# Another order of the work behind the last sort, with an earlier batch's experts on the score banks and three banks for the last attention

**Profile.** How to read it: one execution, slowest core, us unless ns; L and a number is a source line. 1 busy time by engine, 2 the same in 40 slices (tenths; PEclk the granted TensorE clock), 3 DMA queues, 4 the chain that set the end, 5 groups by cost and what they waited for, 6 DMA issues and landing times. The chain is left out here.

```text
span 837.2 us, 12778 instructions
## 1 busy us (share of the span) xinstructions
PE 613.8 (73%) x3776; PEld 354.9 (42%) x3781; DVE 622.1 (74%) x2537; ACT 374.3 (45%) x817; POOL 403.5 (48%) x555
## 2 busy tenths in 40 slices
PE   3472199359875997689778977897649876699585
PEld 1230044125443643464356435643436344365264
DVE  7499678995895789888996899688948898321232
ACT  2200037215732585257534753476315742576443
POOL 4200024221467635974488447844756249744223
PEclk9955559756989999999999998999989999999777
DMA  6320000210230003200330023002300020030020
GB/s 178 102 89 0 0 28 2 83 47 14 87 121 8 16 27 130 84 18 26 112 103 17 27 102 113 17 14 102 114 1 16 14 102 0 16 114 1 0 114 13
DMA packets 41626, 45.51 MB, mean 54 GB/s; under 512 B 4560, under 2 KB 39504, under 8 KB 39504
## 3 DMA queue, kind: packets, MB, share of 16 engines
q1 hardware_dynamic: 41552, 44.65, 16.0%
HBM read 23.14 MB, written 2.23 MB: 30 GB/s over the span
## 5 line engine op out<-in xcount | busy, mean ns | idle before, releaser
L993 DVE MAX8 top<-s_ps 128x8 f32<-128x64 f32 (+4 forms) x1920 | 312.8, 237 | 75.4 <-PE s_ps L728 73.8
L909 ACT ACTIVATE p_t<-t_ps 128x512 f32<-128x512 f32 x320 | 181.1, 596 | 85.8 <-PE t_ps L774 81.2
L726 PE MATMUL s_ps<-k_st,q_st 72*128 72x128 bf16 (+3 forms) x512 | 152.5, 339 | 31.2 <-DVE top L993 15.7
L637 POOL TENSOR_SCALAR_AFFINE_SELECT p_t<-p_t 128x512 f32<-128x512 f32 x128 | 98.2, 781 | 148.5 <-ACT p_t L909 143.4
L774 PE MATMUL t_ps<-q_st,k_st 75*128 75x384 bf16 (+3 forms) x512 | 123.5, 316 | 13.3 <-ACT p_t L909 10.5
L680 POOL TENSOR_TENSOR hid<-hid,gate 128x256 f32<-128x256 f32 x128 | 109.9, 859 | 44.0 <-DVE hid L1175 23.7
L666 POOL TENSOR_TENSOR hid<-silu,lin 128x256 f32<-128x256 f32 x108 | 100.5, 931 | 43.5 <-ACT lin L937 42.8
L728 PE MATMUL s_ps<-mask_q,ident 128*128 128x128 bf16 x512 | 114.4, 241 | 0.0
L787 PE MATMUL y_ps<-p_t,v_pad 128*32 128x512 f32 (+3 forms) x1024 | 95.4, 471 | 18.5 <-POOL p_t L637 18.4
L726 PEld LDWEIGHTS s_ps<-k_st,q_st 72*128 72x128 bf16 x512 | 52.7, 104 | 120.6 <-DVE top L993 83.2
L844 PE MATMUL t_ps<-hid,wd 128*128 128x256 f32 x216 | 71.9, 415 | 41.8 <-POOL hid L680 41.1
(11 more groups left out here) (143 smaller groups left out, 996.5 us busy)
## 6 DMA issues: line engine op xcount, KB each, us to landing
gate<-gates_t SPq DMA_DIRECT2D x16, 1024.0 KB, 5.6
q_st<-parts SPq DMA_DIRECT2D x72, 128.0 KB
k_st<-parts SPq DMA_DIRECT2D x72, 128.0 KB
x_in<-in_L_attn_x SPq DMA_DIRECT2D x8, 256.0 KB, 2.8
x_res<-in_L_attn_x SPq DMA_DIRECT2D x8, 256.0 KB, 3.0
out<-f_summed SPq DMA_DIRECT2D x8, 256.0 KB, 2.2
wu<-in_L_ffn_w SPq DMA_DIRECT2D x1, 512.0 KB, 5.7
wv<-in_L_ffn_w SPq DMA_DIRECT2D x1, 512.0 KB, 6.6
```

Of the source, the lines that this page charges most:

```text
L637: last = nc.gpsimd.affine_select(out=on_diagonal, in_=on_diagonal, compare_op=ALU.is_ge, fill=0.0, base=0, pattern=[[0, 4], [1, P]], chann ...
L726: nc.tensor.matmul(bank[:, 0:w], q_st[p][0:KROWS, h * T + qt * P:h * T + qt * P + P], k_st[p][0:KROWS, h * T:h * T + w], start=True, stop= ...
L909: nc.scalar.activation(dst, src, ACT.Relu).then_inc(p_ready, 1)
L993: last = nc.vector.max(top[:, r, k, :], s_ps[(b.n * ROWSETS + r) % SBANKS][:, k:w:count])
```

**Timings so far.**

- time, median of 3 runs: 846.92 us (842.58 to 847.13)
- the profiled execution: 839.22 us, span 837.2 us
- PE (TensorE) busy: 613.8 us, 73%
- DVE (VectorE) busy: 622.1 us, 74%
- ACT (ScalarE) busy: 374.3 us, 45%
- POOL (GpSimd) busy: 403.5 us, 48%

**Task.**

```python
def sparsemax_lastdim(z):
    z_sorted = jnp.flip(jnp.sort(z, axis=-1), axis=-1)
    cs = jnp.cumsum(z_sorted, axis=-1)
    rho = jnp.arange(1, d + 1, dtype=z.dtype)
    k = jnp.maximum(jnp.sum(1.0 + rho * z_sorted > cs, axis=-1, keepdims=True), 1)
    tau = (jnp.take_along_axis(cs, k - 1, axis=-1) - 1.0) / k.astype(z.dtype)
    return jnp.maximum(z - tau, 0.0)
...
att = sparsemax_lastdim(jnp.where(causal, q @ k.T / math.sqrt(hd), -jnp.inf))
x = _layernorm(x + (att @ v) @ w_proj + b_proj)
scores = softmax(x @ router_w)
_, sel = jax.lax.top_k(scores + expert_bias, 2)
# swiglu(x, w1, w2, w3) = silu(x @ w1) * (x @ w3) @ w2
ffn = swiglu(x, sw1, sw2, sw3) + sum(score[sel] * swiglu(x, w1[sel], w2[sel], w3[sel]))
x = _layernorm(x + ffn)
```

**Modification.** The last three rounds of the general loop (from the one with the attention of batch 7 on) are replaced by a written-out list. The experts of batch 5 move to the score banks, so attention of batch 7 no longer has to wait for their output bank. Fourteen of their 20 steps stand ahead of that attention and six in it; five steps of batch 6 stand at its end, and the other 15 between the norm and routing of batch 7 and behind them. Attention of batch 7 uses three banks. The transposed input `x1_t` gets two buffers. The scratch tiles of the rarely taken threshold repair go into the sort's tiles.

```diff
--- before.py
+++ after.py
@@ -26,6 +26,9 @@
 HALF = T // 2
 TILES = 2 * NJ
 LAG = 2
+TAIL = B - 3
+LATE_EXPERTS = (1, 4, 7, 10, 13, 16)
+MORE_EXPERTS = (20, 26, 30, 33, 36)
 SLACK = -0.1
 EARLY = 2.2
 TAU_LATENCY = 8.1
@@ -194,13 +197,12 @@
     for _ in project(BATCHES[0]):
         pass
     add("load_stacks", BATCHES[0])
-    for s in range(-1, B + 2):
+    for s in range(-1, B - 1):
         c, b, f, o, p = known(s + 1), known(s), known(s - 1), known(s - 2), known(s + 2)
         order.scores_of(c)
 
-        if s != B:
-            expert = experts(o)
-        if o and s < B:
+        expert = experts(o)
+        if o:
             while order.pe < order.dve - EARLY and next(expert, True) is None:
                 pass
         add("count_short", b)
@@ -227,32 +229,18 @@
         add("copy_out", o)
         chosen, projected = choose(f), project(p)
         order.before_sort = chosen
-        if s == B - 1:
-
-            add("turn_out", o)
-            add("sum_out", o)
-            expert = experts(f)
-            for _ in range(12):
+        for n, _ in enumerate(attention(b)):
+            order.fill()
+            if n == 1:
+                add("turn_out", o)
+            elif n == 3:
+                add("sum_out", o)
+            elif n == 12:
+                add("scale_out", o)
+            if n > 6 and n % 5 == 0:
+                next(projected, None)
+            if n > 3:
                 next(chosen, None)
-            for n, _ in enumerate(attention(b)):
-                if n == 12:
-                    add("scale_out", o)
-                next(chosen, None)
-                if next(chosen, True):
-                    next(expert, None)
-        else:
-            for n, _ in enumerate(attention(b)):
-                order.fill()
-                if n == 1:
-                    add("turn_out", o)
-                elif n == 3:
-                    add("sum_out", o)
-                elif n == 12:
-                    add("scale_out", o)
-                if n > 6 and n % 5 == 0:
-                    next(projected, None)
-                if n > 3:
-                    next(chosen, None)
         for _ in projected:
             pass
         for _ in chosen:
@@ -261,6 +249,80 @@
         add("copy_y", b)
         add("project_y", b)
         add("load_stacks", p)
+
+    b, f, o = BATCHES[B - 1], BATCHES[B - 2], BATCHES[B - 3]
+    expert, chosen = experts(o), choose(f)
+    for _ in range(8):
+        next(expert)
+    add("residual", f)
+    add("count_short", b)
+    add("flags", b)
+    next(expert)
+    add("fix", b)
+    add("turn_tau", b)
+    add("scale_x1", f)
+    next(expert)
+    next(expert)
+    next(expert)
+    next(chosen)
+    next(expert)
+    next(expert)
+    add("pad_v", b)
+    add("load_residual", b)
+    add("bias_residual", b)
+    for n, _ in enumerate(attention(b)):
+        for _ in range(4):
+            next(chosen, None)
+        if n in LATE_EXPERTS:
+            next(expert, None)
+        if n == LATE_EXPERTS[-1]:
+            for _ in expert:
+                pass
+            add("copy_out", o)
+            expert = experts(f)
+        if n in MORE_EXPERTS:
+            next(expert)
+    add("copy_y", b)
+    add("project_y", b)
+    next(expert)
+    add("residual", b)
+    next(expert)
+    next(expert)
+    add("scale_x1", b)
+    add("turn_out", o)
+    add("sum_out", o)
+    chosen = choose(b)
+    for n in range(3):
+        next(expert)
+    next(chosen)
+    add("scale_out", o)
+    next(expert)
+    for _ in range(2):
+        next(chosen)
+    next(expert)
+    for n in range(22):
+        next(chosen, None)
+        if n in (8, 14, 20):
+            next(expert)
+    for _ in chosen:
+        pass
+    for _ in expert:
+        pass
+    add("copy_out", f)
+    add("turn_out", f)
+    expert = experts(b)
+    next(expert)
+    next(expert)
+    add("sum_out", f)
+    next(expert)
+    next(expert)
+    add("scale_out", f)
+    for _ in expert:
+        pass
+    add("copy_out", b)
+    add("turn_out", b)
+    add("sum_out", b)
+    add("scale_out", b)
     return order.items
 
 
@@ -337,8 +399,6 @@
         short_i = sb("short_i", [1, ROWSETS], I32)
         fix_tau = sb("fix_tau", [P, 1])
         fix_sum = sb("fix_sum", [P, 2])
-        fix_over = sb("fix_over", [P, T], BF16)
-        fix_over2 = sb("fix_over2", [P, T], BF16)
         fix_open = sb("fix_open", [P, 1], BF16)
         open_i = sb("open_i", [1, 1], I32)
         tau_t = sb("tau_t", [ROWSETS, P])
@@ -354,7 +414,7 @@
         rstd = sb("rstd", [P, QT])
 
         x1 = [sb(f"x1_{i}", [P, QT, C]) for i in range(3)]
-        x1_t = sb("x1_t", [P, T])
+        x1_t = [sb(f"x1_t{i}", [P, T]) for i in range(2)]
         score = sb("score", [P, QT, NE])
         biased = sb("biased", [P, QT, NE])
         equal = sb("equal", [P, QT, NE])
@@ -458,10 +518,17 @@
                 if kind in parts_of:
                     parts_of[kind](b, *args)
 
+        def banks_of_attention(b):
+
+
+            if b.n == B - 1:
+                return t_ps[0], t_ps[1], work
+            return t_ps
+
         def banks_of_experts(b):
 
 
-            if b.n >= B - 2:
+            if b.n >= TAIL:
                 return s_ps[0], s_ps[1], s_ps[2]
             return work, t_ps[0], t_ps[1]
 
@@ -763,11 +830,14 @@
                 if n == 0:
                     pe.wait_ge(tau_rows, 48 * b.n + 48)
                 if n == 1 and b.n > 1:
-                    pe.wait_ge(o_copied, b.n - 1)
-
+                    pe.wait_ge(o_copied, min(b.n - 1, TAIL))
+
+                banks = banks_of_attention(b)
+                if n == 2 and len(banks) > 2:
+                    pe.wait_ge(o_read, TAIL)
                 if b.n or n > 1:
-                    pe.wait_ge(p_ready, JOBS * b.n + n - 1)
-                bank = t_ps[n % 2]
+                    pe.wait_ge(p_ready, JOBS * b.n + n + 1 - len(banks))
+                bank = banks[n % len(banks)]
                 col = 0
                 for j, kt in tiles:
                     h, w = 4 * j + g, T - kt * P
@@ -809,7 +879,7 @@
             def logits(b):
                 pe.wait_ge(x1_copied, b.n + 1)
                 for t in range(QT):
-                    last = nc.tensor.matmul(misc[:, t * NE:(t + 1) * NE], x1_t[:, t * P:(t + 1) * P], rw[:],
+                    last = nc.tensor.matmul(misc[:, t * NE:(t + 1) * NE], x1_t[b.p][:, t * P:(t + 1) * P], rw[:],
                                             start=True, stop=True)
                 last.then_inc(logits_ready, 1)
 
@@ -820,7 +890,7 @@
 
             def up(b, j):
                 half, k = j // NJ, j % NJ
-                if j == 0 and b.n >= B - 2:
+                if j == 0 and b.n >= TAIL:
                     pe.wait_ge(s_free, ROWSETS * B + SBANKS)
                 elif j == 0:
 
@@ -831,7 +901,7 @@
                 if j > 1:
                     pe.wait_ge(up_act, 2 * TILES * b.n + 2 * j - 2)
                 bank = banks_of_experts(b)[j % 2]
-                xs = x1_t[:, half * HALF:(half + 1) * HALF]
+                xs = x1_t[b.p][:, half * HALF:(half + 1) * HALF]
                 nc.tensor.matmul(bank[:, 0:HALF], wu[:, k, :], xs, start=True, stop=True)
                 nc.tensor.matmul(bank[:, HALF:T], wv[:, k, :], xs, start=True, stop=True).then_inc(up_ready, 1)
 
@@ -902,10 +972,12 @@
                     act.wait_ge(av_done, 12 * b.n + 3 * g + blk - 2)
                 act.wait_ge(t_ready, JOBS * b.n + n + 1)
                 j = tiles[0][0]
+                banks = banks_of_attention(b)
+                bank = banks[n % len(banks)]
                 if blk == 2:
-                    dst, src = p_t[2][:, j:j + 2, :], t_ps[n % 2][:].rearrange("p (a n) -> p a n", a=2)
+                    dst, src = p_t[2][:, j:j + 2, :], bank[:].rearrange("p (a n) -> p a n", a=2)
                 else:
-                    dst, src = p_t[blk][:, j, :], t_ps[n % 2][:]
+                    dst, src = p_t[blk][:, j, :], bank[:]
                 nc.scalar.activation(dst, src, ACT.Relu).then_inc(p_ready, 1)
 
             def copy_y(b):
@@ -915,8 +987,9 @@
 
             def turn_x1(b):
                 act.wait_ge(x1_turned, b.n + 1)
-                act.wait_ge(up_ready, TILES * b.n)
-                nc.scalar.copy(x1_t[:], misc[:]).then_inc(x1_copied, 1)
+                if b.n > 1:
+                    act.wait_ge(up_ready, TILES * (b.n - 1))
+                nc.scalar.copy(x1_t[b.p][:], misc[:]).then_inc(x1_copied, 1)
 
             def softmax(b):
                 act.wait_ge(route_step, ROUTE * b.n + 2)
@@ -1059,9 +1132,9 @@
 
             def newton_step():
 
-                nc.vector.scalar_tensor_tensor(out=fix_over[:], in0=misc[:], scalar=fix_tau[:, 0:1], in1=zeros[:],
+                nc.vector.scalar_tensor_tensor(out=m_a[:, 0:T], in0=misc[:], scalar=fix_tau[:, 0:1], in1=zeros[:],
                                                op0=ALU.subtract, op1=ALU.max, accum_out=fix_sum[:, 0:1])
```

(2 more changed lines are left out.)

**Outcome.** Run time went down by 0.51%.

The changed kernel takes 839.78 us (median of 20 runs, 834.21 to 844.20), the kernel before 844.19 us on the same chips (20 runs, 839.61 to 847.13). The ratio is 0.9949 with a 95% interval of 0.9929 to 0.9969, a gain of 4.4 us. The profiled execution took 840.6 us, its span is 838.6 us.

A forecast was written before the change was run, and what follows sets the result against it. TensorE's in-order queue was taken to delay attention behind the last sort, with GpSimd pacing the expert steps ahead. Earlier start -7, shorter attention -10, moved steps +5 sum to -12 us: 835 us, range 828 to 842.

The forecast's parts named there:

- Fourteen expert steps ahead of attention instead of 20, and the count of short rows free of them: Behind the last sort: four fewer GpSimd products give 6 us, earlier count and moved output work about 1.
- Attention shorter by the products that left it, at 0.43 us for each: Last attention: with 9 ups and 9 downs left in it, it lasts 44 us instead of 53.8.
- The moved steps run in TensorE's idle time behind attention, for 5 us: Attention's end to last gates' load: 13 ups and 15 downs, about 17.6 us, fill TensorE's waiting; 5 us charged.
- strongest other way: Routing: 11 interleaved steps hold it 1.49 us each, last four 6, gate load 4.3; about 856 us; slower: 0.07.
- What the last steps hold back is the load of the gates, and the experts of batch 7 and the output behind them stay as they are: Behind the transposed gates: last four steps delay the gate load, within the 5 us charged; everything later is unchanged.

**Why the prediction was wrong: the early end was forecast, the routing stretch was not.**

The forecast was 835 us from 846.92, 12 us less: attention would start 7 us earlier and last 10 us less, and 5 us would be given back in the stretch behind it. Measured were 844.19 us before and 839.78 us after, 4.4 us less (ratio 0.9949, 0.9929 to 0.9969). The direction was right, the size less than half of the forecast. That 839.78 us lies inside the range given, 828 to 842, is partly luck: the forecast started from 846.92 us, the median of 3 runs. From the 844.19 us of 20 runs the same 12 us give 832, and the range ends at 839.3.

**The main cause.** Attention of the last batch ended 18.5 us earlier, but 16.2 us of that were given back behind it, because the 15 expert steps that moved out of attention into the norm and routing of the last batch did not fit into the idle time there: with these steps left out the tail, from the start of the last sort to the end, was 143.55 us instead of 156.7, so they cost 13.1 us where they now stand. The other 3.1 us were given back without them: 2.0 us in that stretch, where batch 6's output is now copied and transposed ahead of the first up projection, and 1.0 us behind it. The account of the tail, in us from the traces (158.9 before, 156.7 after):

| term | forecast | measured |
|---|---|---|
| start of attention (49.2 to 42.1 behind the start of the sort) | -7 | -7.1 |
| length of attention (53.8 to 42.4) | -10 | -11.4 |
| end of attention to the first up projection of batch 7 (17.6 to 31.6) | +5, with the next line | +14.0 |
| that projection to the end (38.3 to 40.6) | | +2.25 |
| sum | -12 | -2.2 |

- *Fourteen expert steps ahead of attention instead of 20, and the count of short rows free of them*: right in sum, but not as priced. Four products fewer on GpSimd were to give 6 us, the earlier count and the rest 1. In the traces the count follows the sort by 0.8 us instead of 4.5, which is 3.8 us; from the count to attention it is 13.0 us instead of 15.7; the sort is 0.6 us shorter. Behind the count TensorE now sets the pace: it was busy for 11.9 of 12.9 us (10.0 of 15.7 before), from 711.1 to 718.7 with a granted clock of 0.50, behind a wait of 7.20 us for the sort. So the size came out partly by luck. Work put into those 7.20 us was not tried.
- *Attention shorter by the products that left it, at 0.43 us for each*: right in size; 42.4 us where 44 were given. TensorE was busy for 49.3 of the 53.8 us before and for 36.4 of the 42.4 us after, so its busy time fell by 12.9 us and the stretch by 11.4. No run separates the products that left from the third bank, which the forecast gave nothing.
- *The moved steps run in TensorE's idle time behind attention, for 5 us*: this step failed. It priced 17.6 us of TensorE's products against a stretch in which TensorE mostly waits, and left the other engines' queues out of the sum. An expert step is work for four engines, and each runs its queue in order. The prediction's strongest other way named this mechanism, each interleaved step holding the routing chain, but priced it too high: 26.7 us, 16.4 of them for 11 interleaved steps. Measured against the kernel with the steps left out, the 11 delay the transposed gates by 8.0 us, and the last four lengthen the way from there to the first up projection by 4.0. With TensorE's products of these steps left out and all else kept, the stretch was still 27.8 us long (31.6 with them, 19.6 with the steps left out altogether), so 8.3 of the 12.0 us that the steps add to it come through ScalarE, VectorE, GpSimd and the waits among them (granted clock 0.63 and 0.68 in the two variants).

How the queues do it shows in when the links of the chain start, in us behind the end of attention. Three columns are variants of the changed kernel: the 15 steps moved behind the transposed gates, the 15 steps left out on all engines, and left out on TensorE alone.

| link | before | changed | steps behind the routing | steps left out | steps without TensorE's products |
|---|---|---|---|---|---|
| residual sum, VectorE | 1.90 | 3.79 | 1.90 | 1.91 | 1.90 |
| transposing the normed rows, TensorE | 9.06 | 12.85 | 7.68 | 8.31 | 10.40 |
| routing, VectorE | 12.81 | 17.61 | 11.48 | 12.07 | 15.64 |
| transposing the gates, TensorE | 17.41 | 25.02 | 16.42 | 17.03 | 22.60 |
| first up projection of batch 7 | 17.60 | 31.59 | 39.06 | 19.57 | 27.83 |

Interleaved, the steps delay the transposed gates by 8.6 us against the same kernel with the steps behind the routing (25.02 against 16.42). Put behind, they take 20.8 us on their own and the tail is 6.4 us longer than with the interleaving. So interleaving hides about a third of the steps, where the forecast let 17.6 us of products cost 5. The residual sum shows one such place, VectorE in the changed kernel:

```profile
769.89 0.42 DVE L1248 TENSOR_TENSOR hid<-silu,lin 128x256 f32<-128x256 f32 x1 [6.98 <-ACT lin L1010]
770.23 0.68 DVE L1184 TENSOR_TENSOR summed<-misc,x_res 128x512 f32<-128x512 f32 x1
```

VectorE sat idle for 6.98 us, but in its list the expert's product stands ahead of the residual sum; the product came through TensorE and ScalarE first, and the sum, whose input was there at 768.3 with the last product of the projection (L866, from 767.15 for 1.16 us), started at 770.2.

- *What the last steps hold back is the load of the gates, and the experts of batch 7 and the output behind them stay as they are*: the wrong wait, and not so by 2.25 us. The load was indeed late (29.5 us behind attention instead of 19.5), but the first gated product of batch 7 waited for VectorE's product (its row names `hid`, not the load), which came late because TensorE first waited for and transposed batch 6's output and then ran the up projections at its 1.2 GHz level. Then the normalising of that output stood on GpSimd between the first and the next gated product; TensorE waited 2.51 us and fell to the lower level again (granted clock 0.50 from 808.0 to 810.8). With that output placed eight steps later the tail fell by 3.5 us, to 153.2, the clock stayed at 1.00, and only then was the load what the product waited for. How much of the 3.5 us is the queue and how much the clock was not separated.

What stays open: the medians differ by 4.4 us (2.6 to 6.0 by the interval) and the tails by 2.2. The tail of the kernel before repeated (158.9 and 159.0 us in two profiles); the start of the last sort lay between 678.3 and 684.4 us in eight profiles of kernels that do the same work ahead of it. The tail of the changed kernel was read once. The kernel before itself had a median of 843.35 us (25 runs) and 840.59 us (13 runs) in two later sets, so whole times are compared within a set only. Where the other 2 us lie was not settled.

**What to carry to other kernels.**

An idle engine in a chain of small dependent steps is not free room for work that passes through several engines: every engine on its way runs in order, so the filler waits behind the chain and the chain behind the filler. Price a move by all four queues. A filler none of whose parts stands ahead of a link that becomes ready sooner should cost less; such an order of the 15 steps was not tried here. When work leaves a stretch paced by one engine, ask where the same engine pays for it later: 18.5 us were won here and 16.2 paid back.

**What the runs showed of the hardware that was not expected.**

The routing's small product on VectorE took 0.19 us both times in the last routing of the kernel before and 0.71 us where GpSimd ran a gated product at the same time. VectorE and GpSimd of the changed kernel:

```profile
787.67 0.73 POOL L747 TENSOR_TENSOR hid<-hid,gate 128x256 f32<-128x256 f32 x1 [2.73 <-DVE hid L1248]
787.72 0.71 DVE L1220 TENSOR_TENSOR equal<-equal,order 128x32 f32<-128x32 f32 x1
```

and, earlier in the same routing, a step whose first input is in PSUM, beside such a product:

```profile
784.20 0.73 POOL L747 TENSOR_TENSOR hid<-hid,gate 128x256 f32<-128x256 f32 x1 [0.36 <-DVE hid L1248]
784.26 0.19 DVE L1204 TENSOR_TENSOR score<-misc,most 128x32 f32<-128x32 f32 x1
```

The step of 0.71 us lasts until GpSimd's product ends (788.40 and 788.43). It happened twice in the last routing, 1.0 us of the chain together. The Trainium skill, GPSIMD Engine Reference, section "1. Specifications", says that GpSimd's SBUF interfaces are shared with VectorE and that instructions of VectorE with two SBUF inputs contend for them; the trace agrees, for the step of L1220 reads two tiles in SBUF, and the one of L1204, with one input in SBUF, keeps its 0.19 us.

TensorE's granted clock in the stretch behind attention was 0.66 in the kernel before, 0.63 without the products and 0.99 in the changed kernel: the moved steps kept it at the 2.4 GHz level. There the chain's own products were shorter (0.60 us against 1.06 us for each of the records that transpose the normed rows), but no run shows what that is worth in the time. It did not last: behind the stretch the clock fell to the 1.2 GHz level twice (0.50 from 798.0 to 800.6 and from 808.0 to 810.8), each time behind a wait of TensorE (0.68 and 2.51 us), and with batch 6's output placed later it stayed at 1.00 there.
